# Cross-attention and mixture-of-experts block: stack rows every fourth row, two-term stores, a reordered prologue

## The edit

1. **Rows.** Term c of feature d now lies in row 4d + c of each half (`RSTEP` is 4), for d from 0 to 15. Rows 4d + 3 are left: rows 3 and 7 (`BIAS_ROW`) are the bias rows, the others hold zero in `KS`. Score and maxima products both take all 64 rows of a half. For the maxima the bias rows of `QS` must be zero, so `load_stack` first copies two zero rows of `KS` over them, with two small transfers (from stack 3 on).
2. **Stores.** A slot is stored with one transfer of 128 rows and two terms. The third copy is made by the loads: a stack is loaded with three transfers of 32 rows for `KS` and six of 16 rows for `QS`. The slot's rows are now ordered (feature, half, head); the weights' columns are permuted on the host for that.
3. **Initial fill.** ACT writes one column (1 in the bias rows, 0 elsewhere) over `KS[s]`; DVE zeroes `QS[0]`, POOL `QS[1]` and `QS[2]`.
4. **Low terms.** DVE makes the low terms of the context. The first six K/Q slots keep their low term on DVE; for the six of the second batch ACT writes the sum into `TMP` and the high term into the slot, which frees the bank, and POOL subtracts (step `job`, L579 of the changed kernel).
5. **Order.** In the prologue all jobs of the first batch and both T jobs of the second come before the first maximum. Then LEAD = 22 maxima follow with one job after every second one. Only from maximum 12 on is the product issued twice. Stack 1 is loaded after store 5, stack 2 right behind it, and the first bias rows after all stores.

```diff
-LEAD = 24
+LEAD = 22
 TERMS = 3
-KROWS = TERMS * DK
 HP = P // 2
+RSTEP = HP // DK
+BIAS_ROW = TERMS
+ZERO_ROW = BIAS_ROW + 2 * RSTEP
...
+    for m in range(LEAD):
+        steps.append(("max", m))
+        if m % 2 and n < NJ:
+            steps.append(("job", n))
+            n += 1
+        if m == UG - 3:
             steps.append(("wo",))
...
+        if m == UG + 1:
+            steps.append(("negmax", 0))
+    steps += [("job", i) for i in range(n, NJ)] + [("mid", NJ - 1), ("clear",)]
...
                 sp.wait_ge(job_free[n % 4], n // 4 + 1)
...
+                if c >= PARTS_RING:
+                    sp.wait_ge(kq_lo, c - PARTS_RING + 1)
+                dst = ks_d[b, m, :, tb] if kind == "K" else qs_d[b, m]
+                sp.dma_start(dst.rearrange("c d l j t -> (d l j) c t"), raw(parts[c % PARTS_RING]))\
+                    .then_inc(kq_stored[c], 16)
...
                     sp.wait_ge(scores_done, tiles_upto(UG * (g - SLOTS + 1) - 1))
+                    for r in (BIAS_ROW, HP + BIAS_ROW):
+
+                        sp.dma_start(raw(QS[s][r:r + 2 * RSTEP - 1:RSTEP, :, :]), raw(KS[s][ZERO_ROW:ZERO_ROW + 2 * RSTEP - 1:RSTEP, :, :]))\
+                            .then_inc(stk_loaded[s], 16)
                 for tb in range(2):
-                    sp.wait_ge(stored_k[tb][l], 32)
-                    sp.dma_start(raw(KS[s][tb * HP:tb * HP + KROWS, :, :]),
-                                 ks_d[b, m, l, :, :, :, tb * N:(tb + 1) * N].rearrange("p d j t -> (p d) j t"))\
+                    sp.wait_ge(kq_stored[kq_of[("K", b, m, tb)]], 16)
+                for c, term in enumerate((0, 0, 1)):
+                    sp.dma_start(raw(KS[s][c::RSTEP, :, :]), ks_d[b, m, term, :, :, l].rearrange("a d j t -> (a d) j t"))\
                         .then_inc(stk_loaded[s], 16)
...
+                sp.wait_ge(kq_stored[kq_of[("Q", b, m, 0)]], 16)
+                for c, term in enumerate((0, 1, 0)):
+                    for tb in range(2):
+                        sp.dma_start(raw(QS[s][tb * HP + c:(tb + 1) * HP:RSTEP, :, :]), qs_d[b, m, term, :, l])\
+                            .then_inc(stk_loaded[s], 16)
...
-                if c == 4:
+                if c == 5:
                     load_stack(1)
-                if c == 8:
-                    load_bias(0)
                     load_stack(2)
+            load_bias(0)
...
+                    pool.wait_ge(kq_full, c - PARTS_RING + 1)
+                    pool.wait_ge(job_free[n % 4], n // 4 + 1)
+                    pool.tensor_tensor(parts[c % PARTS_RING][:, 1, :], kq_sum[c % 2],
+                                       raw(parts[c % PARTS_RING][:, 0, :]), ALU.subtract).then_inc(kq_lo, 1)
+                elif st[0] == "zero":
+                    pool.memset(raw(QS[st[1]][:, :, :]), 0.0).then_inc(qs_init[st[1]], 1)
...
+                else:
+                    c0 = it[1] * T + it[2] * N
+                    dve.wait_ge(split_hi, i + 1)
+                    dve.tensor_tensor(ctx_hl[1][:, :, c0:c0 + N], craw[:, :, c0:c0 + N],
+                                      raw(ctx_hl[0][:, :, c0:c0 + N]), ALU.subtract).then_inc(ctx_lo, 1)
...
-                    for _ in range(2):
+                    for _ in range(1 if m < UG - 4 else 2):
```

More of the change, by code:

```diff
@@ L330, in xattn_ffn @@
         const_step = sem("const_step")
-        ones = sem("ones")
+        one_row = sem("one_row")
+        one_sum = sem("one_sum")
+        ks_init = sem("ks_init")
+        qs_init = [sem(f"qs_init{i}") for i in range(SLOTS)]
         acc_zero = sem("acc_zero")
@@ L345, in xattn_ffn @@
         kq_hi = sem("kq_hi")
-        kq_stored = [[sem(f"kq_stored{c}_{l}") for l in range(2)] for c in range(len(kq_jobs))]
+        kq_full = sem("kq_full")
+        kq_lo = sem("kq_lo")
+        kq_stored = [sem(f"kq_stored{c}") for c in range(len(kq_jobs))]
         stk_loaded = [sem(f"stk_loaded{i}") for i in range(SLOTS)]
@@ L472, in load_chunk @@
                 if c == 0:
[L473 to L475 removed]
+                    for done in kq_stored[-PARTS_RING:]:
+                        sp.wait_ge(done, 16)
                 if c >= 2:
@@ L538, in _ @@
                 pool.memset(t[:, :], 0.0).then_inc(const_step, 1)
-            pool.wait_ge(const_step, 4)
+            pool.memset(one_rows[:, :], 0.0).then_inc(const_step, 1)
+            pool.wait_ge(const_step, 5)
+            for k in range(4):
+                pool.affine_select(out=one_rows[:, k:k + 1], in_=one_rows[:, k:k + 1], compare_op=ALU.not_equal,
+                                   fill=1.0, base=-(HP * (k // 2) + BIAS_ROW + RSTEP * (k % 2)), pattern=[[0, 1]],
+                                   channel_multiplier=1).then_inc(one_row, 1)
             for t in (ident, identb):
@@ L691, in job @@
                     if c >= PARTS_RING:
-                        for done in kq_stored[c - PARTS_RING]:
-                            act.wait_ge(done, 32)
-                    act.activation(parts[c % PARTS_RING][:, 0, :], bank[n % 4][:, :], ACT.Identity,
-                                   bias=kq_bias(kind, m)).then_inc(kq_hi, 1)
+                        act.wait_ge(kq_stored[c - PARTS_RING], 16)
+                        if c >= PARTS_RING + 2:
+                            act.wait_ge(kq_lo, c - PARTS_RING - 1)
+                        act.activation(kq_sum[c % 2], bank[n % 4][:, :], ACT.Identity,
+                                       bias=kq_bias(kind, m)).then_inc(kq_full, 1)
+                        act.activation(parts[c % PARTS_RING][:, 0, :], bank[n % 4][:, :], ACT.Identity,
+                                       bias=kq_bias(kind, m)).then_inc(job_free[n % 4], 1)
+                    else:
+                        act.activation(parts[c][:, 0, :], bank[n % 4][:, :], ACT.Identity,
+                                       bias=kq_bias(kind, m)).then_inc(kq_hi, 1)
             def unit(n):
@@ L823, in job @@
                                       ALU.subtract).then_inc(job_free[n % 4], 1)
-                if kind in "KQ":
+                if kind in "KQ" and kq_of[jobs[n]] < PARTS_RING:
                     c = kq_of[jobs[n]]
                     dve.wait_ge(kq_hi, c + 1)
-                    hi, lo = parts[c % PARTS_RING][:, 0, :], parts[c % PARTS_RING][:, 1, :]
+                    hi, lo = parts[c][:, 0, :], parts[c][:, 1, :]
                     dve.scalar_tensor_tensor(out=lo, in0=bank[n % 4][:, :], scalar=kq_bias(kind, m), in1=raw(hi),
@@ L1106, in maxima @@
                 s, j, qt = g % SLOTS, r // QT, r % QT
-                rows = slice(half * HP, half * HP + KROWS)
+                rows = slice(half * HP, (half + 1) * HP)
                 return pe.matmul(ring_bank(("max", m), half), QS[s][rows, j, qt * P:(qt + 1) * P],
```

103 lines of the change are left out of this document (40 added, 63 removed).

## What the kernel has to compute

```python
def layernorm(x): return (x - mean(x)) / sqrt(var(x) + 1e-5)        # over 256 features
x = x + xattn(layernorm(x), ctx, ctx)    # x (2, 512, 256), ctx (2, 1024, 256), float32
x = x + ffn(layernorm(x))

def xattn(Q, K, V):                      # 16 heads of 16 features
    q, k, v = heads(Q @ W_Q.T + b_Q), heads(K @ W_K.T + b_K), heads(V @ W_V.T + b_V)
    probs = softmax(q @ k.T / sqrt(16))  # per batch and head: 512 x 1024
    return merge(probs @ v) @ W_O.T + b_O

def ffn(x):                              # shared expert of 512, 8 experts of 256, two of 8 chosen
    shared = (silu(x @ sw1) * (x @ sw3)) @ sw2
    routed = sum_e comb[:, e] * (gelu(x @ ew1[e]) @ ew2[e])
    return shared + routed
```

## Baseline

| | us |
|---|---|
| median of 3 runs | 433.05 |
| lowest, highest | 429.18, 446.2 |
| profiled execution, its own time | 430.49 |
| its span | 428.6 |
| PE busy (share of the span) | 389.7 (91%) |
| DVE busy | 308.0 (72%) |
| ACT busy | 204.2 (48%) |
| POOL busy | 129.0 (30%) |
| mean share of full TensorE clock | 0.916 |

### Profiler output for the unedited kernel

One profiled execution on the slowest core, in us unless ns is written; L12 is line 12 of the kernel. 1 busy time (PEld: TensorE's weight loads), 2 busy tenths in 40 slices (PEclk: granted clock), 3 DMA queues, 4 the chain that ended last, 5 costly groups with the idle time before them and its releaser, 6 DMA issues.

```text
span 428.6 us, 7142 instructions
## 1 busy us (share of the span) xinstructions
PE 389.7 (91%) x2760; PEld 237.0 (55%) x2760; DVE 308.0 (72%) x459; ACT 204.2 (48%) x366; POOL 129.0 (30%) x164
## 2 busy tenths in 40 slices
PE   5835999799989898989999999999999979999996
PEld 1625557433333232323337335348999869899996
DVE  4895995866979697975985931606578976587885
ACT  3531222456878687976883895572122202221221
POOL 7383005000303223241333213200038726205720
PEclk9975999857999799995999997599999969999999
DMA  7789767900907145260801010001002313101401
GB/s 251 253 216 257 189 166 148 277 4 4 192 9 171 30 91 114 69 134 4 187 15 54 2 50 5 4 0 53 0 27 85 96 41 100 49 2 50 127 23 49
DMA packets 27202, 38.56 MB, mean 90 GB/s; under 512 B 5536, under 2 KB 17184, under 8 KB 26400
## 3 DMA queue, kind: packets, MB, share of 16 engines
q1 hardware_dynamic: 27168, 38.10, 34.5%
HBM read 27.15 MB, written 10.49 MB: 88 GB/s over the span
## 4 chain that ended last, share of the span: by engine, by line
PE 65%; DMA 12%; DVE 11%; SPq 5%; issue 3%; ACT 2%; POOL 1%; ACTq 0%
PE psum L1031 36%; DMA QS<-qs_d 11%; PE psum L1177 11%; PE psum L1101 10%; PE psum L1108 5%; DVE xn L807 2%; DVE negm L931 2%; SPq L468 1%; DVE x_sb L917 1%; DVE nt L803 1%; ACT PB L707 1%; SPq L452 1%; DMA x_sb<-in_x_dram 1%; SPq L506 1%; SPq L481 1%
## 5 line engine op out<-in xcount | busy, mean ns | idle before, releaser
L931 DVE TENSOR_REDUCE negm<-psum 128x1 f32<-128x1024 f32 x128 | 154.5, 1221 | 39.5 <-PE psum L1108 38.8
L707 ACT ACTIVATE PB<-psum 128x512 f32<-128x512 f32 x256 | 139.1, 598 | 55.0 <-PE psum L1101 47.9
L1108 PE MATMUL psum<-KS,QS 48*128 48x512 f32 x304 | 97.5, 478 | 9.4 <-DMA QS<-qs_d 6.1
L1101 PE MATMUL psum<-QS,KS 50*128 50x512 f32 x256 | 100.0, 504 | 0.3 <-ACT PB L707 0.3
L1177 PE MATMUL psum<-PB,VA 128*17 128x256 f32 x1024 | 89.0, 424 | 2.1 <-ACT TMP L741 2.1
L1101 PEld LDWEIGHTS psum<-QS,KS 50*128 50x128 f32 x256 | 41.6, 206 | 55.2 <-ACT PB L707 44.2
L722 ACT ACTIVATE PB<-psum 128x512 f32<-128x512 f32 x40 | 22.1, 596 | 102.4 <-PE psum L1031 102.3
L625 POOL TENSOR_SCALAR R<-RAW 128x512 fp32r<-128x512 f32 x32 | 22.1, 689 | 109.2 <-PE psum L1031 79.8
L1108 PEld LDWEIGHTS psum<-KS,QS 48*128 48x128 f32 x304 | 40.0, 198 | 19.8 <-DVE negm L931 8.9
L1031 PE MATMUL psum<-XT,R 128*128 128x512 f32 x192 | 47.0, 394 | 0.0
L1177 PEld LDWEIGHTS psum<-PB,VA 128*17 128x17 f32 x1024 | 17.8, 98 | 51.3 <-issue 41.9
(11 more groups left out here) (131 smaller groups left out, 373.3 us busy)
## 6 DMA issues: line engine op xcount, KB each, us to landing
RAW<-in_ew_dram SPq DMA_DIRECT2D x32, 256.0 KB, 2.7
KS<-ks_d SPq DMA_DIRECT2D x16, 384.0 KB, 6.3
QS<-qs_d SPq DMA_DIRECT2D x16, 384.0 KB, 8.9
ks_d<-SWH SPq DMA_DIRECT2D x16, 256.0 KB, 3.4
ks_d<-SWH SPq DMA_DIRECT2D x16, 128.0 KB, 3.1
qs_d<-SWH SPq DMA_DIRECT2D x8, 256.0 KB, 5.7
RAW<-in_sw_dram SPq DMA_DIRECT2D x6, 256.0 KB, 2.9
x_sb<-in_x_dram SPq DMA_DIRECT2D x2, 512.0 KB, 6.1
```

The lines of the kernel that those rows point to most:

```text
L707: act.activation(PB[:, n % PR, i * N:(i + 1) * N], bank[t % 3], ACT.Exp, scale=DK ** -0.5).then_inc(exp_done, 1)
L931: dve.tensor_reduce(negm[:, g % 2, r // QT, r % QT:r % QT + 1], psum[:, k0:k0 + 2, :].rearrange("p a n -> p (a n)"), AX.X, ALU.max, negate ...
L1101: pe.matmul(bank[t % 3], KS[s][rows, j, kp * P:(kp + 1) * P], QS[s][rows, j, :], start=True, stop=True).then_inc(scores_done, 1)
L1108: return pe.matmul(ring_bank(("max", m), half), QS[s][rows, j, qt * P:(qt + 1) * P], KS[s][rows, j, :], start=True, stop=True)
```

## Timing with the edit

New time over old: 0.905, so faster.

| | before | after |
|---|---|---|
| median | 431.12 us (4 runs, 424.5 to 446.2) | 386.51 us (4 runs, 384.47 to 388.26) |
| ratio, 95% interval | | 0.905, 0.894 to 0.917 |
| profiled execution, its own time | 430.49 | 386.84 |
| its span | 428.6 | 385.0 |
| mean share of full TensorE clock | 0.916 | 0.978 |

The change makes the kernel 9.5% faster. (The ratio compares undisturbed runs only; by it the 433.05 us on which the forecast was set become 392.) The sum was made on the profiled executions, so it is judged on them. Their span fell by 43.6 us where the steps summed to 29.6.

The account below looks back on a forecast made before the run. PE and DVE bound together at full clock, with stack waits, half-clock stretches and a POOL-held prologue on top. From 430.49 us, -6.8 - 9.1 + 0.7 - 7.7 - 7.2, plus 0.5 for zeroing, gave 401 us; range 390 to 418.

Parts of the forecast that it names:

- units: two maxima more, zeroing, stack waits, two half-clock stretches: Units: +0.7 us for maxima, half a microsecond for zeroing transfers, -7.7 for waits, -7.2 for stretches behind waits.
- The long one at the start I keep: Opening of the units: the 20 us stretch at half clock was expected to remain, so no gain was counted.
- my factor of 0.43 per microsecond at half clock: Time lost per microsecond at half clock, from value products starting 1.22 us apart at full clock, 2.14 at half.
- First part: Prologue up to the first maximum: context subtractions leave POOL, fills still stop DVE; maxima at 35 against 41.76, -6.8 us.
- I put both at nothing against each other: Ahead of the first K product: DVE's two added context subtractions and its no longer waiting for POOL cancel, 0 us.
- Second part: Prologue from first maximum to first score: six pairs at 2.45 us, five at 2.9, 0.4 for turning; -9.1 us.
- the cover of 1 us: End of the prologue: POOL ready at about 57 for maxima that PE turns at 58; otherwise PE waits.
- Stack loads: In the units: a load of eleven issues was taken at 12.0 us, against 12.6 us available with two more units.
- The term of 7.7 us: In the units: PE's five waits for a stack disappear, -7.7 us.
- the clock stays down elsewhere: Rival, chance 0.22: the 7.2 us are not won, 408 us; or prologue pairs run at half clock, 414 us.
- the slow rival: Rival on stack loads, chance 0.04: small transfers follow one another instead of overlapping, making the kernel slower, near 485 us.
- the 392 case: Rival, chance 0.15: the clock does not drop as the units begin, which saves 8.6 us, giving 392 us.

Follow-up runs that it names:

- the kernel with single products: The changed kernel with no maxima product of the prologue issued twice; 382.39 us, ratio 0.886 to the kernel before.

## Afterwards

### Why the forecast was right in kind and 14.5 us too high

| step of the forecast | forecast | trace |
|---|---|---|
| prologue up to the first maximum | -6.8 | -9.5 |
| from there to the first score | -9.1 | -7.2 |
| units: two maxima more, zeroing, stack waits, two half-clock stretches | -13.7 | -23.1 |
| feed-forward stage | 0 | -3.7 |
| sum | -29.6 | -43.6 |

**The step that failed** is "The long one at the start I keep": the mechanisms held, and this term of the sum was mis-sized. I kept 20 us at half clock; 6.5 came in the profiled execution and none in its second trace. I also counted three stretches where there were five, and took those at 263 and at 345 us for given. The arithmetic itself closes. By my factor of 0.43 per microsecond at half clock, all 50.7 us in the units of before (20, 7.1, 9.6 and 14) are worth 21.8; with the waits, 7.7, and less 0.7 for two maxima, a trace without any should save 28.8. The second trace of the changed kernel has 185.73 us for the units against 214.35: 28.6. The first has 13 us at half clock left, 5.6, and saved 23.1 (28.8 - 5.6 = 23.2). So the prices used here were right and the number of microseconds at half clock was not. I gave this case 0.15 as a rival, at 392 us. Two thirds of it came in the profiled execution (13.5 of 20 us, 5.8 us of time) and all of it in the second trace. With the end stretch, 14 us before and 6.5 after (3.2), and the feed-forward stage's 3.7 us, it makes 12.7 of the 14.0 us of the miss. The 3.7 us, and whether 0 or 7 us remain at the opening, are luck.

**First part.** The mechanism was right to the instruction: the scaling drawn out over two fills, a hole of 4.03 us (3 to 5 forecast), V products at half clock. But "I put both at nothing against each other" was wrong. With the context on DVE the K products come earlier, and POOL's power ends, so that its fills begin, at 20.93, where I had taken 23.5 from before. I had the V products at 29.5; they came at 26.84. The run with the context on POOL shows this part directly: its power starts at 22.90 in place of 19.97. It holds in the new order only; in the kernel before, the same move made the power start 2.2 us later.

**Second part.** Pairs took 2.49 and 2.75 to 2.78 us where I took 2.45 and 2.9, which nearly cancels. Two things were left out: the first two pairs took 5.96 us (32.27 to 38.23) because DVE has two low terms of the transposes (1.29) ahead of its first maximum, and the last job with its wait takes 2.6 us, not 1.7. Together that is the missing 1.9 us. POOL was ready at 55.36 and PE turned at 56.39: the cover of 1 us that I named was there.

**Stack loads.** The waits went, as forecast, for a reason that I had only half. I credited two units of lead and took 12.0 us for a load; it takes 9, and the rows alone, or the lead alone, would have removed the waits. The term of 7.7 us came out right by either.

**The rivals.** That the clock stays down elsewhere did not happen: the single maxima of the prologue stayed at full clock. Loads were early, not late; eleven transfers of 16 to 256 KB overlapped, so the slow rival had no ground. The range ended at the middle of the 392 case; with the spread that I gave the forecast itself, 6 us downwards, that case reaches 386.

**Open.** Why the stretches at the opening and at the end of the units are short or absent in the changed kernel. It is no chance of one execution, by the sums over all of them. The lead is part of it: with LEAD = 22 the opening stretch of the kernel before lasted 10 us in the one trace there is, not 20. The changed kernel's score and maxima products also take 64 rows in place of 50 and 48; whether this keeps the clock up was not tried.

### What to carry to other kernels

Count every stretch at half clock in the whole trace, ask of each what stands ahead of it, and give those without a known cause a range from zero to their length, since a second trace of the same kernel may have none. Two remedies for one wait hide each other, so undo each against the old state of the other before you say which one worked. A write-only fill on POOL is not free beside DVE: put it behind the short single-input operations that others wait for.

### What the runs showed of the hardware

- Loads to 32 (or 16) rows spaced by four moved at 227 to 249 GB/s with DMA engines 0.72 to 0.76 busy; the same transfers to neighbouring rows began as fast, with the engines up to 1.02 busy, and fell to 169 GB/s at 1.09. A load took 9 us against 12.2. SP's issues were the slower ones for the spaced rows, 3.75 us for six against 2.74, which cost nothing here.
- DVE's single-input operations in SBUF stood still behind POOL's work: 0.17 us became 3.10 behind two fills, 1.38 became 8.68 behind two subtractions and two fills. The two-input subtraction ran beside the same fills at 1.18 us. How the wait is shared out varies: in the kernel with single products the scaling was let go after the first fill (1.35 us) and the four normalisations then took 2.62 in place of 1.38, a loss of 2.4 us in all against 2.9. Behind POOL's context subtractions, which read SBUF where the fills only write, two-input operations stood still too: in the kernel before, the multiplication of 4 columns at 23.73 us took 2.36 us in place of 0.16.
- Idle time of 4.03 us ahead of the V products was followed by 4.63 us for them, 3.53 us by 4.64 in one trace and 3.14 in another, 1.11 us by 3.14.
